# Steps of two attention layers placed over a whole batch, the last products with v a group later, memory shared between three layers

## The diff under test

A batch's steps get places from 0 to 4 (one unit for each group), from a table for each layer (`PLAN_T`, `PLAN_A`), and are sorted once over the batch instead of once in each group. Within a group the scores come in a row, the products with v of tiles 0 to 2 follow the scores at fixed counts, and that of tile 3 (with the tail's product in layer a) moves behind the first scores of the next group. The fourth middle part of the q/k split and its stores become a step of their own (`qm`). The residual is loaded and added for the next batch. The q/k stacks, identity, masks and an arena (the buffers of the q/k split) are kept across the layers: layer t's last batch loads the stacks of layer a's first batch (`load_following`), and layer a loads the shared expert's weights, three chunks of its features and the first four experts' weights into the arena and the stacks (`ahead`). The 32 text rows of the four batches are gathered into one tile of 128 rows and sent with 8 sends at the end; so there are 136 sends instead of 160, and the sends of the third batch are all issued before the experts' block.

```diff
-EARLY, HELD = 10, 24
+PLAN_T = dict(late_from=3, late_at=3, early=((8, (0,)), (12, (1,)), (16, (2,))), mx=(0.0, 1.0), tr=0.206, on=(0.129, 0.134), load=(0.0, 0.3, 0.049, 0.0), v=(0.0, 0.12), middle=((0.328, 0.85), (1.065, 1.8), None, None, (), ()), last=((0.647, 0.855), (1.082, 1.8), None, None, (), ()), zero=None, x=0.0, qk=(0.487, 0.867), qm=(1.247, 1.369), xv=0.717, res=(2.0, 2.5))
+PLAN_A = dict(late_from=3, late_at=3, early=((8, (0,)), (12, (1,)), (13, (2,))), mx=(0.0, 0.982), tr=0.13, on=(0.149, 0.286), load=(0.0, 0.3, 0.0, 0.0), v=(0.119, 0.107), middle=((0.808, 1.008), (1.587, 2.465), (2.246, 2.963), (2.927, 3.227), ((3.19, 4.0, 13),), ((0.0, 0.4, 6), (1.0, 2.0, 11), (2.0, 2.2, 2))), last=((0.5, 0.7), (0.62, 1.12), (1.081, 1.881), (1.881, 2.081), ((1.881, 4.0, 22),), ((0.0, 0.4, 6), (1.0, 1.8, 13))), gather=0.259, zero=(0.0, 3.95), x=0.093, qk=(0.467, 0.776), qm=(1.401, 1.444), xv=1.032, res=(2.04, 3.23), ahead=(0.3, 2.0))
...
-    w = P if t < S_IMG // P else S_TXT
-    return pool.indirect_dma_start(slot_rows, bass.IndirectOffsetOnAxis(slot_of[0:w, bb % 2, t, j:j + 1], 0),
-                                   rows[0:w, bb % 2, t, :], None)
+    return pool.indirect_dma_start(slot_rows, bass.IndirectOffsetOnAxis(slot_of[:, bb % 2, t, j:j + 1], 0),
+                                   rows[:, bb % 2, t, :], None)
...
-    def score_steps(g):
-        out, at = [], 0
-        for j in range(KT):
-            ahead = min(SU, units_of[j][-1] + 5)
-            out += [("s", g, u) for u in range(at, ahead)] + [("av", g, j)]
-            at = max(at, ahead)
-        out += [("s", g, u) for u in range(at, SU)]
-        return out + ([("ot", g)] if TAIL else [])
+    PLAN = PLAN_A if causal else PLAN_T
+    LATE_FROM, LATE, SENT = PLAN["late_from"], sum(n for _, _, n in PLAN["middle"][4]), \
+        sum(n for _, _, n in PLAN["last"][4])
+
+    def late_products(db, g):
+
+        return [("av", db, g, j) for j in range(LATE_FROM, KT)] + ([("ot", db, g)] if TAIL else [])
+
+    def score_steps(g, first):
+
+        late = late_products(*((0, g - 1) if g else (-1, G - 1))) if g or not first else []
+        runs, at = [], 0
+        for after, xs in [(PLAN["late_at"], late)] + [(n, [("av", 0, g, j) for j in js]) for n, js in PLAN["early"]]:
+            runs += [[("s", g, u)] for u in range(at, after)] + ([xs] if xs else [])
+            at = after
+            if xs is late:
+                end = len(runs)
+        runs += [[("s", g, u)] for u in range(at, SU)]
+
+        def length(x):
+            if x[0] == "ot" or x[0] == "s" and score_units[x[2]][0] == "tail":
+                return 0.4
+            j = x[3] if x[0] == "av" else score_units[x[2]][0]
+            part = (KT - j if causal else KT) / KT
...
-    SENDS = VT * TOPK
+    SENDS = KT * TOPK
...
-        out = []
+
+        at, free = [], []
...
-            if k < 3 and not first and router is not None:
-                lo, hi, end = ((18, 24, 0.4), (24, 36, 1.0), (36, SENDS, 0.3))[k]
-                put(0.0, end, last_sends(lo, hi))
...
+            steps, end = score_steps(k, first)
+            at += steps
+            free.append(end)
+
+        def put(place, steps):
+            lo, hi = place
+            at.extend((lo + (hi - lo) * (i + 0.5) / len(steps), x) for i, x in enumerate(steps))
+
+        def behind(k, wait, length=0.01):
+
+            return max(k + wait, free[k] + 0.001), max(k + wait, free[k] + 0.001) + length
+
+        for k in range(G):
+            if k < 2 or not last:
+                maxima = [("mx", k // 2, (k + 2) % G, u) for u in range(MU)]
+                put((k + 0.5 if first and k == 0 else k + PLAN["mx"][0], k + PLAN["mx"][1]), maxima)
+            if k < 3 or not last:
+                put((k + 0.5, k + 0.51) if first and k == 0 else (k + PLAN["tr"], k + PLAN["tr"] + 0.01),
+                    [("tr", (k + 1) // G, (k + 1) % G)])
+            if k > 0 or not first:
+                put(behind(k, *PLAN["on"]), turned(*((0, k - 1) if k else (-1, G - 1))))
+            if k > 0 and (not last or following):
+                put(behind(k, PLAN["load"][k]), [("load_following", k - 1) if last else ("load", 1, k - 1)])
+        if first:
+            put((0.0, 0.5), [("mx", 0, 1, u) for u in range(AHEAD, MU)])
+            if projected:
+                put((-0.1, 0), v_steps())
+        else:
+            put(behind(0, PLAN["load"][0]), [("load", 0, 3)])
+            put(behind(0, *PLAN["v"]), v_steps())
+            out, norm, choice, places, sends, rest = PLAN["last" if last else "middle"]
+            put(out, output_steps())
+            put(norm, norm_steps())
+            if router is not None:
+                put(choice, choice_steps())
+                put(places, place_steps())
+                put((places[1] + PLAN["gather"], places[1] + PLAN["gather"] + 0.01), [("gather",)])
+                n = 0
+                for lo, hi, count in sends:
+                    put((lo, hi), [("sd", 0, n + i) for i in range(count)])
+                    n += count
+                n = LATE
+                for lo, hi, count in rest:
+                    put((lo, hi), last_sends(n, n + count))
+                    n += count
+        if not last or following:
+            put((PLAN["x"], PLAN["x"] + 0.01), [("load_x",)])
+            put(PLAN["qk"], project_steps(S_TXT if last else TAIL))
+            put(PLAN["qm"], [("qm",)])
+        if not last:
+            put((PLAN["xv"], PLAN["xv"] + 0.01), [("load_xv",)])
+        if residual is not None:
+            put(PLAN["res"], [("load_res",), ("add_res",)])
+        if last and ahead:
+            put((PLAN["ahead"][0], PLAN["ahead"][0] + 0.01), [("ahead", 0)])
+            put((PLAN["ahead"][1], PLAN["ahead"][1] + 0.01), [("ahead", 1)])
+        if slot_rows is not None:
+            put((1.0, 4.0), [("fill", i) for i in range(8)])
+        if results is not None:
+            put(PLAN["zero"], [("zero", i) for i in range(9)])
+        return [x for _, x in sorted(at, key=lambda y: y[0])]
...
-        prologue = [("load", 1, 0), ("load", 1, 1), ("load_xv",), ("load", 1, 2), ("load", 1, 3)] + first_maxima
+        prologue = [("load_xv",)] + first_maxima
...
-                ("epilogue", turned(-1, 3) + output_steps() + last_sends(EARLY, HELD) + norm_steps() +
-                 (choice_steps() + place_steps() if router is not None else []))]
+                ("epilogue", late_products(-1, G - 1) + ([("load_following", 3)] if following else []) +
+                 ([("ahead", 2)] if ahead else []) + turned(-1, 3) + [y for x in output_steps() for y in
+                                              ([x] + (last_sends(SENT + 2 * x[1], SENT + 2 * x[1] + 2) if x[0] == "cp" else []))] +
+                 last_sends(SENT + 6, SENDS) + norm_steps() +
+                 (choice_steps() + place_steps() + [("gather",)] if router is not None else []))]
     MISC_KINDS = ("tr", "ot", "on", "nt", "qt", "qk", "v", "ct", "cp", "nx", "lg", "text", "rp")
...
-        q_stack = sb("q_stack", [P, G, GH, S], BF16)
-        k_stack = sb("k_stack", [P, G, GH, S], BF16)
-        qk_full = sb("qk_full", [P, 4, SX], F32)
-        qk_rest = sb("qk_rest", [P, 4, SX], F32)
-        qk_part = sb("qk_part", [P, 4, PARTS, SX], BF16)
+        q_stack = kept.q_stack[:, :, 0:GH * S].rearrange("p g (h t) -> p g h t", h=GH)
+        k_stack = kept.k_stack[:, :, 0:GH * S].rearrange("p g (h t) -> p g h t", h=GH)
+        qk_full = kept.arena[:, 0:4 * SX].rearrange("p (m t) -> p m t", m=4)
+        qk_rest = kept.arena[:, 4 * SX:8 * SX].rearrange("p (m t) -> p m t", m=4)
+        qk_part = kept.arena[:, 8 * SX:14 * SX].bitcast(BF16).rearrange("p (m c t) -> p m c t", m=4, c=PARTS)
...
+                elif x[0] == "gather":
+                    bb = b - 1
+                    sp.wait_ge(s_route, bb * ROUTED + CHOICE + PLACES)
+                    r = slice(S_TXT * bb, S_TXT * bb + S_TXT)
+                    sp.dma_start(text_rows[r, :], rows[0:S_TXT, bb % 2, KT, :]).then_inc(s_text, 16)
+                    sp.dma_start(text_slots[r, :], slot_of[0:S_TXT, bb % 2, KT, :]).then_inc(s_text, 16)
...
-                    b = b + (x[1] if len(x) > 1 else 0)
+                    b = b + 1
...
+                elif x[0] == "load_following":
+                    g = x[1]
+                    sp.wait_ge(s_av_done, (NB - 1) * (G * KT) + (KT + (g + 1) * KT))
+                    sp.wait_ge(s_qk_stored[g // 2], 64 * NB + 64)
+                    q, k = (following[2][a, 0:1, g].rearrange("b c d h t -> (b c d) (h t)") for a in range(2))
+                    load_stack(q, k, g, GH * S_ALL)
+                elif x[0] == "ahead":
+                    if x[1] == 0:
+                        for stored in s_qk_stored:
+                            sp.wait_ge(stored, 64 * NB)
+                        for dst, src, q in ahead.weights:
+                            sp.dma_start(dst, src).then_inc(q, 16)
...
```

(124 more changed lines are left out.)

157 lines of the change are left out of this document (84 added, 73 removed).

## What the kernel has to compute

```python
h = _L0_tok_ref(x, ...)                      # 4 x 512 x 256, 16 heads of 16, softmax, output product
h = jnp.concatenate([h, txt], axis=1)        # 4 x 544 x 256
h = h + _L0_attn_ref(_layernorm(h), ...)     # the same, causal
h = h + _L0_ffn_ref(_layernorm(h), ...)
...
# _L0_ffn_ref: T = 2176 tokens
scores = jax.nn.sigmoid(x @ router_weight.T)
_, idx = jax.lax.top_k(scores + e_score_correction_bias, K)   # K = 8 of E = 32
pos = jnp.cumsum(onehot, axis=0) - onehot                     # place of each token at its expert
slot = jnp.where(keep, e_flat * CAP + pos, E * CAP)
buf = jnp.zeros((E * CAP + 1, H), x.dtype).at[slot].set(x[tok])
gu = jnp.einsum('ech,eoh->eco', xe, gate_up_proj)
h = jax.nn.silu(jnp.minimum(g, LIMIT)) * jnp.clip(u, -LIMIT, LIMIT)
ye = jnp.einsum('eci,ehi->ech', h, down_proj)
routed = ...                                                  # weighed sum of each token's 8 rows
shared = jax.nn.silu(hidden_states @ shared_gate.T) * (hidden_states @ shared_up.T) @ shared_down.T
```

## The kernel as it stood

| | |
|---|---|
| time, median of 3 (lowest to highest) | 1015.6 us (1013.32 to 1018.23) |
| the profiled execution: its time, its span | 1021.91 us, 1020.1 us |
| TensorE busy, mean granted clock | 878.9 us (86%), 0.916 |
| VectorE, ScalarE, GpSimd busy | 571.2, 470.3, 412.0 us |
| indirect sends of rows to slots (L73) | 160, of 0.945 us each |
| indirect sends of results (L1379) | 128, 134.9 us in all |
| DMA | 201.69 MB, mean 198 GB/s |

### Its profile

How to read it: one execution, slowest core, us unless ns; L and a number is a source line. 1 busy time by engine, 2 the same in 40 slices (tenths; PEclk the granted TensorE clock), 3 DMA queues, 4 the chain that set the end, 5 groups by cost and what they waited for, 6 DMA issues and landing times.

```text
span 1020.1 us, 16276 instructions
## 1 busy us (share of the span) xinstructions
PE 878.9 (86%) x5538; PEld 474.2 (46%) x5538; DVE 571.2 (56%) x1605; ACT 470.3 (46%) x967; POOL 412.0 (40%) x443
## 2 busy tenths in 40 slices
PE   5799999999998399899898898839969999999981
PEld 2123443433532144565465465524645666666550
DVE  3748768768660476665965968541213333333656
ACT  3156666576477026546546445411003555555400
POOL 4021040040040503023277476676741666666650
PEclk9579999999999679999899899959989999999986
DMA  5708629458353584666495695259346788886979
GB/s 169 156 21 243 172 75 285 128 145 262 103 164 129 145 248 111 175 190 168 143 337 152 196 317 178 93 173 339 129 142 186 251 262 249 264 275 214 313 265 344
DMA packets 127273, 201.69 MB, mean 198 GB/s; under 512 B 16084, under 2 KB 95444, under 8 KB 127188
## 3 DMA queue, kind: packets, MB, share of 16 engines
q1 hardware_dynamic: 113880, 161.58, 53.4%
q0 software_dynamic: 13312, 39.08, 10.5%
HBM read 98.49 MB, written 101.97 MB: 197 GB/s over the span
## 4 chain that ended last, share of the span: by engine, by line
PE 23%; POOL 17%; DVE 9%; issue 8%; DMA 7%; SPq 1%; ACT 1%; DVEq 0%; ACTq 0%; POOLq 0%
POOL results L1379 10%; POOL slot_rows L73 6%; PE a_ob L646 4%; PE a_mx L585 3%; DVE a_masked L1093 3%; PE a_ms L682 3%; DMA results<-e_y,e_place_of 3%; DMA results<-r_rows,e_place_of 2%; PE a_sc L626 2%; PE a_ms L695 2%; PE a_ms L757 2%; PE e_yp L1410 1%; PE e_gu L1439 1%; DMA a_k_stack<-qk_a 1%; PE a_sc L629 1%
## 5 line engine op out<-in xcount | busy, mean ns | idle before, releaser
L1099 DVE TENSOR_REDUCE t_neg_max<-t_mx 128x1 f32<-128x512 f32 x256 | 165.6, 685 | 67.7 <-PE t_mx L585 66.0
L73 POOL DMA_INDIRECT slot_rows<-r_rows,r_slot_of x160 | 151.2, 945 | 94.8 <-issue 46.7
L824 ACT ACTIVATE t_probs<-t_sc 128x512 f32<-128x512 f32 x256 | 136.0, 597 | 47.7 <-PE t_sc L626 47.6
L1093 DVE CUSTOM_DVE_ANT_0 a_masked<-a_mx,a_mask_q 128x128 bf16<-128x128 f32 (+3 forms) x256 | 116.1, 485 | 55.8 <-PE a_mx L585 55.0
L824 ACT ACTIVATE a_probs<-a_sc 128x512 f32<-128x512 f32 (+1 forms) x176 | 89.5, 557 | 75.8 <-PE a_sc L629 74.8
L1439 PE MATMUL e_gu<-e_xgT,e_gate_up 128*128 128x512 f32 x256 | 117.9, 604 | 3.9 <-issue 3.9
L585 PE MATMUL t_mx<-t_k_stack,t_q_stack 96*128 96x512 bf16 x256 | 108.1, 424 | 10.0 <-issue 4.5
L626 PE MATMUL t_sc<-t_q_stack,t_k_stack 98*128 98x512 bf16 x256 | 95.4, 403 | 7.2 <-ACT t_probs L824 6.6
L1379 POOL DMA_INDIRECT results<-e_y,e_place_of x68 | 70.3, 1034 | 64.6 <-ACT e_y L1507 25.5
L585 PE MATMUL a_mx<-a_k_stack,a_q_stack 96*128 96x128 bf16 (+3 forms) x256 | 69.8, 329 | 29.7 <-DMA a_k_stack<-qk_a 16.7
L1379 POOL DMA_INDIRECT results<-r_rows,e_place_of x60 | 64.6, 1076 | 40.0 <-DMA results<-r_rows,e_place_of 18.4
(11 more groups left out here) (182 smaller groups left out, 1437.2 us busy)
## 6 DMA issues: line engine op xcount, KB each, us to landing
slot_rows<-t_empty SPq DMA_DIRECT2D x32, 640.0 KB, 4.9
e_xg<-slot_rows SPq DMA_DIRECT2D x32, 640.0 KB, 5.0
results<-a_zeros SPq DMA_DIRECT2D x34, 512.0 KB
e_gate_up<-in_gate_up SPq DMA_DIRECT2D x32, 256.0 KB, 3.4
e_plane<-results SPq DMA_DIRECT2D x7, 1152.0 KB, 8.1
e_plane<-results SPq DMA_DIRECT2D x7, 1024.0 KB, 10.1
qk_t<-t_qk_part SPq DMA_DIRECT2D x32, 192.0 KB, 2.8
qk_a<-a_qk_part SPq DMA_DIRECT2D x24, 204.0 KB, 2.9
```

The costliest lines, as they stand in the source:

```text
L73: return pool.indirect_dma_start(slot_rows, bass.IndirectOffsetOnAxis(slot_of[0:w, bb % 2, t, j:j + 1], 0), rows[0:w, bb % 2, t, :], None)
L824: nc.scalar.activation(probs[:, u, 0:w], sc[bank][:, 0:w], ACT.Exp, scale=SCALE).then_inc(s_exp[bank], 1)
L1093: m = nc.vector.tensor_tensor_reduce(masked[:, u % 2, w * n_:w * n_ + w], src[:, w * n_:w * n_ + w], mask_q[:, S_IMG - w:S_IMG], -1.0, 3e3 ...
L1099: nc.vector.tensor_reduce(neg_max[:, g % 2, i, hs[0]:hs[0] + len(hs)], src[:, 0:w * len(hs)].rearrange("p (h k) -> p h k", h=len(hs)), AX. ...
```

## Forecast, written ahead of the run

The prediction took TensorE to bound most of all three layers, with time to be had where it idles or runs at half clock. Its terms, 17 + 18 + 14 + 3 = 52 us off 1015.6, gave 964 us, 80% range 940 to 990.

## On the chip

Run time went down by 3.0%.

The changed kernel takes 984.9 us (median of 4 runs, 983.08 to 988.29) against 1015.92 us for the kernel before: a ratio of 0.9699, 95% interval 0.9663 to 0.9735. The profiled execution of the changed kernel spans 981.3 us.

The account below looks back on a forecast made before the run.

Parts of the forecast that it names:

- The second boundary, forecast 18 us: Between layer a and the experts: the chain of sends sets the experts' start, and shortening it gains 18 us.
- 16 sends of 1.26 us each: Second boundary: sixteen held sends of the third batch leave the chain, 20 us, of which 18 us are counted.
- the whole wait of 10.5 us for features: Second boundary: TensorE's wait of 10.5 us for the features falls away.
- The first boundary, forecast 17 us: Between layers t and a: 12 us of the wait for stacks and 5 us of the clock, 17 us.
- the 12 us counted: First boundary: of TensorE's 12.8 us wait for layer a's first stacks, 12 us go by loading them in layer t.
- The 5 us for the clock: First boundary: TensorE works at a granted clock of 0.50 after the wait; 5 us of this is gained.
- Layer a, forecast 14 us: Within layer a: scores in a row and late products fill part of the waits and idle time, 14 us.
- Layer t, forecast 3 us with the start: Layer t and the start: 3 us, an estimate, as TensorE is seldom idle there.
- The way to end slower: Both layers: loads ahead hold up the sync queue's stores and stacks, some 10 us per batch, about 1040 us; chance slower 0.04.

## Looking back

### Why the prediction was right in sign and its gain two thirds too high

What made the kernel faster is less idle time of TensorE (21.6 us less) and less busy time for the same matmuls (10.5 us less, at a mean granted clock of 0.936 for 0.929), in layer t and at the first boundary above all. "Before" is here a second profile of the kernel before (span 1013.4 us, timed at 1015.26 us), nearer to the timed runs than the one shown ahead. Of 32.1 us between it and the profile after (span 981.3 us) 13.9 us came from layer t, 8.5 us from the first boundary up to layer a's first score, 6.3 us from layer a, 2.3 us from the experts' stage, and only 0.8 us from the second boundary, where the forecast had its largest term. The forecast summed 52 us, to 964 us; the timed medians fell by 31 us, from 1015.92 to 984.9 us (ratio 0.9699, 0.9663 to 0.9735). That this lies within the stated 940 to 990 us is partly luck: layer t gave 11 us more than its term, and without them the time would have been about 996 us.

**The second boundary, forecast 18 us, measured 0.8 us: the step that failed.** The forecast took 16 sends of 1.26 us each off the chain that sets the experts' start. That chain did get shorter: from layer a's last product to the load of the first expert's rows it took 106 us before (644.8 to 750.89 us) and 95 us after (615.8 to 711.08 us), with 77 and 62 sends in it. But the forecast never asked how long TensorE's own work is up to the same point: before, TensorE was busy 64.7 of the 74.7 us from the shared expert's start to the experts' start, so that no more than 10 us could come from the sends unless that start moved ahead too. Before, the experts' start waited for the rows:

```profile
747.54 0.86 POOL slot_rows L73
...
748.70 2.11 DMA slot_rows<-r_rows,r_slot_of
...
750.89 4.20 DMA e_xg<-slot_rows
...
755.13 1.97 PE e_tp L1427 x8
```

(Chain of waits of the kernel before, second profile: the last send, its landing, the load of the rows, and TensorE's first transposes of them.) After, the chain of waits runs from the shared expert's first product to the experts' first transposes (e_tp) through TensorE, but for 1.4 us on ScalarE and VectorE in between:

```profile
658.76 23.73 PE e_gu L1465 x48
682.49 6.91 PE e_yp L1478 x32
689.40 13.73 PE e_gu L1465 x32
703.13 6.91 PE e_yp L1478 x32
...
718.31 7.17 PE e_yp L1478 x32
725.49 0.87 PE e_tp L1495 x8
```

The rows had been issued at 711.08 us, with a median of 4.7 us to landing: some 9 us of slack. TensorE's work on the shared expert, 66.5 us from 658.8 us on, had become the bound, and with the gathering of text rows undone (160 sends for 136) the time didn't move beyond its interval (ratio 0.9664, 0.961 to 0.9717).

And TensorE started that work late, because the sends had come in front of something else. The change issues the third batch's sends before the boundary, at the end of layer a, in GpSimd's queue ahead of the last batch's norm. TensorE waited 13.9 us for normed rows there (2.9 us before), so that the stretch from layer a's last product to the shared expert's start grew by 7.4 us, although the wait of 10.4 us for features had gone; 6.9 us until the experts' block began stood in its place. With these sends put behind the norm that stretch shrank from 43.0 to 31.6 us; the whole gained about 4 us (980.97 us, ratio 0.9653, 0.9622 to 0.9685, which overlaps that of the change), as then the sends bound again: TensorE waited 3.4 us for the rows. The two chains lie that close together, so neither can give 18 us alone. The Trainium skill ("PSUM — Partial Sum Buffer", section "Engine vs sequencer instructions") says that GpSimd's queue is strictly first in, first out; the trace agrees, as the norm's shift began at 632.88 us behind eleven sends, with its input ready at 623.7 us.

**The loads ahead at the second boundary were worth about half of the wait that the forecast saw fall away, and were spent.** The forecast had the whole wait of 10.5 us for features go. But of that wait (10.4 us in the second profile) 5.2 us had passed before the experts' block began at 675.1 us, while VectorE still worked on the last batch's places; the loads took the other 5.3 us. With these loads undone alone the kernel took 8.6 us more (ratio 0.9784, 0.9731 to 0.9837), and the shared expert began 9.9 us later after layer a's last product; this is more than the 5.3 us, as that kernel's load took 10.2 us, with all of the shared expert's weights ahead of the features and not a part of them as before. The late norm (11.0 us more of waits for normed rows) ate this gain, so that it isn't seen in the sum.

**The first boundary, forecast 17 us, measured 8.5 us.** Of the wait for the first stacks (13.1 us in the second profile, 12.8 in the first) 5.2 us stayed as a wait for the block's own start, so that 7.9 us went for the 12 us counted: loading ahead takes the load out of the boundary and leaves the boundary. The 5 us for the clock didn't come at all. Right after the boundary TensorE still worked at 0.50 (1.2 GHz) until past 340 us, 8.14 us busy between 330 and 340 us, and the stretch from layer a's first maxima to its first score took 20.5 us for 21.1 us before. TensorE had been idle for much of the time from 310 to 330 us (5.62 and 3.79 us busy in ten): the clock had fallen before the boundary was reached (0.99 from 310 to 320 us, 0.50 from there to 340 us; layer a's first maxima start at 326.0 us), at the end of layer t's last batch, and the loads ahead took nothing from that. With the loads ahead undone at both boundaries the first one took 24.2 us for 17.8 us.

**Layer a, forecast 14 us, measured 6.3 us, of which 2 to 5 us of idle time are clear of scatter.** The forecast wanted scores in a row and late products to fill waits for maxima and for the later stacks. Neither fell: within the layer the waits for maxima came to 9.3 us before and after, and those for stacks grew from 4.0 to 6.4 us. What fell is TensorE's wait to transpose columns of maxima, from 4.8 to 0.7 us, and idle time in small pieces: in all it was 27.9 us before (26.9 us in the first profile), 23.4 us after, and between 22.6 and 24.5 us in five profiles with the order of the change in this layer. The layer's length scatters more, 269.1 to 275.0 us in these five at a granted clock of 0.97 to 0.94, against 275.6 and 278.6 us before. With each group's last product put back ahead of the next group's scores the idle time was 25.8 us and the layer took 277.8 us.

**Layer t, forecast 3 us with the start, measured 14.2 us.** This was called an estimate, on the word that TensorE is seldom idle there. TensorE was idle for 14.5 us of this layer before, in pieces of at most 1.6 us for any cause that the waits name, and for 6.9 us after; and its busy time for the same matmuls fell from 260.6 to 254.4 us, a term that the forecast gave to layer a and the boundary but not to this layer. The two parts have different causes. With the late products alone undone (each group's last product back ahead of the next group's scores) the idle time was 12.4 us, the layer took 267.1 us (275.1 before, 261.2 after), and the whole 7 to 9 us more than the change (993.84 us, ratio 0.9768, 0.9725 to 0.9811); but the busy time stayed at 254.7 us. The granted clock fits that: before, it fell after the first 60 us to 0.84 from 70 to 80 us and to 0.90 from 290 to 300 us; from 60 to 310 us it was 1.00 in the profile after, in the one without the late products, and in four in which other parts were undone. By these profiles the late products gave 5.5 us, all of it idle time. The other 8 us, busy time above all, came with what no run undid: the placing over the whole batch and the steps moved along with it. Which of these it was stays open.

**The way to end slower, loads ahead that hold up the running batches in the sync engine's queue, did not show.** Neither layer grew, and taking the loads ahead out made no layer shorter (layer t 261.6 us, layer a 275.0 us with all of them undone).

### What to carry to other kernels

When a chain of work is shortened, take the length of the next chain to the same point before crediting the gain: here the sends' chain shrank by 11 us, TensorE's stood right behind it and, through a worse order, grew to be the longer one. Work moved out of one wait goes into some engine's queue; look at what stands behind it there, and let a short operation that others wait for go ahead of a row of sends. Before crediting a wait at a boundary, see how much of it passes before the next block begins: loading ahead took 7.9 of 13.1 us at the first boundary and some 5 of 10.4 us at the second. In a stage where one engine is busy over 90%, add up its idle and its busy time over the whole stage, not the list of waits: in layer t small gaps closed by putting a group's last product behind the next group's first scores gave 5.5 us, and 6 us more came as shorter busy time for the same work, with the granted clock no longer falling.

### What the runs showed of the hardware beside that

An indirect send costs GpSimd nearly the same for 32 rows as for 128: the last eight sends of the second profile of before, with 32 rows, took 0.86 us each, those of 128 rows 0.96 us, each with 0.30 us between. The idle time at a boundary between two blocks was mostly not the price of the boundary: at the second one TensorE and GpSimd stood idle for 6.9 and 10.4 us with nothing to load, but VectorE worked on the last batch's places until 656.6 us,

```profile
656.45 0.18 DVE L1138 CAST r_slot_of<-a_key_top 128x40 uint32<-128x40 f32 x1
```

and TensorE's next product started at 658.76 us, 2.1 us later, with two small copies of the text rows and their slots issued in between.
